# Windowed attention on one core: value products in four array quadrants, score masks in eight 64x32 tiles, and new instruction orders

### What is the reference?

```python
# per layer; x is (16, 128, 128); 16 heads of 64, windows of 32 queries
q, k, v = split(shift_tokens(x) @ Wqkv, 3)        # 128 -> 3 * 1024
q, k = rotary(l2norm(q) * qs), rotary(l2norm(k) * ks)
sim  = q @ k.T * 8                                # a window sees itself and the one before
sim  = where((i < j) | (i > j + 32) | (j < 0), -max, sim)
out  = softmax(sim) @ v                           # (16 heads, 128, 64)
x    = concat_heads(out) @ Wo + x                 # 1024 -> 128
x    = (a * gelu(gate)) @ W2 + b2 + x             # a, gate = layernorm(shift_tokens(x)) @ W1 + b1
```

### Which lines change?

`attend` takes all 16 heads of a step in one block in place of two blocks of eight. The two heads of a pair still come from rows 64s of the array, but columns 64o now belong to head pairs `2e + o`, so four neighbouring products use the four 64x64 quadrants. The outputs of s = 0 go to `bank_o`, those of s = 1 to a turn `o` of the product ring, and `oT` and the rows of `wo` are laid out to match. `scores` adds its masks by eight products, each from 64 rows to 32 columns, in place of two of 128 by 128. The lists of all engines are reordered; `project`, the second transpose of probabilities and the feed-forward move to later pieces.

```diff
-        T_ORDER = [("p1", -2), ("x", 1), ("k0", 0), ("p0", -1), ("q0", 0), ("q1", 0), ("k1", 0), ("p1", -1),
-                   ("x", 2), ("q0", 1), ("k0", 1), ("p0", 0), ("q1", 1), ("n0", -2), ("n1", -2), ("k1", 1)]
+        T_ORDER = [("x", 1), ("q0", 0), ("p0", -1), ("k0", 0), ("q1", 0), ("n0", -4), ("n1", -4), ("p1", -1),
+                   ("k1", 0), ("x", 2), ("q0", 1), ("q1", 1), ("p0", 0), ("k0", 1), ("k1", 1), ("p1", 0)]
-        A_ORDER = [("m0", -4), ("m1", -4), ("q1", 0), ("k1", 0), ("v1", 0), ("v0", 0), ("q0", 1), ("k0", 1),
-                   ("q1", 1), ("k1", 1), ("v0", 1), ("v1", 1), ("q0", 2), ("k0", 2)]
+        A_ORDER = [("v1", -1), ("q1", 0), ("k1", 0), ("o", -2), ("v0", 0), ("v1", 0), ("q0", 1), ("k0", 1),
+                   ("m0", -4), ("m1", -4), ("q1", 1), ("k1", 1), ("o", -1), ("v0", 1), ("q0", 2), ("k0", 2)]
...
             def copy_o(q, d, g):
-                act.wait_ge(O_filled, 2 * (2 * q + d) + g + 1)
-                act.activation(oT[:, d % 2, PG * g:PG * (g + 1), :], bank_o[:, :].rearrange("p (a n) -> p a n", a=PG),
-                               ACT.Copy).then_inc(O_copied, 1)
+                b = AR.bank("o", q, d)
+                act.wait_ge(A_filled[b], AR.after("o", q, d))
+                ins = act.activation(oT[:, d % 2, PG * g:PG * (g + 1), :],
+                                     [bank_o, bank_a[b]][g][:, :].rearrange("p (a n) -> p a n", a=PG), ACT.Copy)
...
             def scores(q, d):
...
-                for s in range(2):
-                    pe.matmul(bank_s[s][:, :], ident_b[:, :], smask[:, :], start=True, stop=False, skip_group_check=True)
+                pe.matmul(bank_s[0][:, 0:1], ident_b[:, :], ident_b[:, 0:1], start=True, stop=True, skip_group_check=True)
+                for i in range(P // WINDOW):
+                    queries = slice(WINDOW * i, WINDOW * i + WINDOW)
+                    for s in range(2):
+                        r = slice(64 * s, 64 * s + 64)
+                        m = 64 * s + WINDOW * min(i, 1)
+                        pe.matmul(bank_s[s][queries, :], ident_b[r, m:m + WINDOW], smask[r, :], start=True, stop=False,
+                                  skip_group_check=True)
...
-            def attend(q, d, g):
+            def attend(q, d):
...
-                for p in range(PG):
-                    c = HD * (PG * g + p)
+                for e in range(G * PG // 2):
                     for i, (queries, _) in enumerate(SEGMENTS):
                         for s in range(2):
-                            r = slice(64 * s, 64 * s + 64)
-                            ins = pe.matmul(bank_o[r, P * p + queries.start:P * p + queries.stop], rows[s][i][:, c:c + HD],
-                                            pT[r, g, p, queries], start=True, stop=True)
-                ins.then_inc(O_filled, 1)
+                            for o in range(2):
+                                p = 2 * e + o
+                                ins = pe.matmul([bank_o, bank_a[b]][s][64 * o:64 * o + 64, P * e + queries.start:P * e + queries.stop],
+                                                rows[s][i][:, HD * p:HD * p + HD], pT[64 * s:64 * s + 64, p // PG, p % PG, queries],
+                                                start=True, stop=True)
+                ins.then_inc(A_filled[b], 1)
...
                 if on(q, 1):
-                    product_v(q, 1, 1)
...
+                    product_v(q, -1, 1)
...
-                    attend(q, -1, 0)
...
-                    attend(q, -1, 1)
...
+                    attend(q, -1)
                 if on(q, -2):
                     project(q, -2, 0)
```

More of the change, by code:

```diff
@@ L219, in gated_stack @@
         P_normed = sem("probs_normed")
-        O_filled = sem("o_filled")
         O_copied = sem("o_copied")
@@ L386, in load_wo @@
             def load_wo(layer):
-                w = w_o[ds(layer, 1), :, :].rearrange("a (c p) n -> p (a c) n", p=P)
-                sp.dma_start(wo[:, :, :], w).then_inc(w_ol, 16)
+                w = w_o[ds(layer, 1), :, :].rearrange("a (e o s d) n -> o s d (a e) n", o=2, s=2, d=HD)
+                for o in range(2):
+                    for s in range(2):
+                        sp.dma_start(wo[HD * o:HD * o + HD, PG * s:PG * s + PG, :], w[o, s]).then_inc(w_ol, 16)
             def load_w1(layer):
@@ L422, in slot_v @@
                 par = d % 2
-                for b, name in AR.latest(["v0", "v1"], q, d):
-                    sp.wait_ge(A_read[b], 2 * AR.after(name, q, d))
+                b = AR.bank("v1", q, d)
+                sp.wait_ge(A_read[b], 2 * AR.after("v1", q, d))
                 for s in range(2):
@@ L544, in body @@
             def body(q):
[L545 to L550, removed]
                 if on(q, 0):
@@ L560, in body @@
                     add_q(q, 0, 1)
+                if on(q, -4):
+                    ln_rsqrt(q - 2)
                 if on(q, 0):
@@ L570, in body @@
                     add_q(q, 1, 0)
+                if on(q, -4):
+                    add_bias(q - 2)
                 if on(q, 1):
@@ L582, in body @@
                     add_k(q, 1, 1)
-                if on(q, -2):
-                    ln_rsqrt(q - 1)
                 if on(q, 1):
@@ L588, in body @@
                     scale_k(q, 1, 1)
+                if on(q, 1):
+                    rsqrt_q(q, 1, 1)
+                if on(q, 2):
+                    add_q(q, 2, 0)
             for q in range(Q_FIRST, Q_LOOP[0]):
@@ L742, in copy_o @@
             def copy_o(q, d, g):
-                act.wait_ge(O_filled, 2 * (2 * q + d) + g + 1)
-                act.activation(oT[:, d % 2, PG * g:PG * (g + 1), :], bank_o[:, :].rearrange("p (a n) -> p a n", a=PG),
-                               ACT.Copy).then_inc(O_copied, 1)
+                b = AR.bank("o", q, d)
+                act.wait_ge(A_filled[b], AR.after("o", q, d))
+                ins = act.activation(oT[:, d % 2, PG * g:PG * (g + 1), :],
+                                     [bank_o, bank_a[b]][g][:, :].rearrange("p (a n) -> p a n", a=PG), ACT.Copy)
+                if g == 0:
+                    ins.then_inc(O_copied, 1)
+                else:
+                    ins.then_inc(A_read[b], 2)
             def copy_xn(q):
@@ L770, in body @@
             def body(q):
+                if on(q, -1):
+                    copy_v(q, -1, 1)
+                if on(q, 1):
+                    copy_x(q, 1)
+                if on(q, -1):
+                    softmax_exp(q, -1, 0, 0)
+                if on(q, -1):
+                    softmax_exp(q, -1, 0, 1)
+                if on(q, 0):
+                    square(q, 0, 1, 0)
+                if on(q, -1):
+                    softmax_exp(q, -1, 1, 0)
+                if on(q, 0):
+                    copy_q(q, 0, 0)
+                if on(q, 0):
+                    square(q, 0, 1, 1)
+                if on(q, -2):
+                    copy_o(q, -2, 0)
+                if on(q, -2):
+                    copy_o(q, -2, 1)
+                if on(q, -1):
+                    softmax_exp(q, -1, 1, 1)
+                if on(q, 0):
+                    copy_v(q, 0, 0)
+                if on(q, 0):
+                    copy_k(q, 0, 0)
+                if on(q, 0):
+                    copy_q(q, 0, 1)
+                if on(q, 0):
+                    copy_v(q, 0, 1)
+                if on(q, -4):
+                    copy_xn(q - 2)
+                if on(q, 1):
+                    square(q, 1, 0, 0)
+                if on(q, 0):
+                    copy_k(q, 0, 1)
+                if on(q, 1):
+                    square(q, 1, 0, 1)
                 if on(q, -4):
@@ L774, in body @@
                     gelu(q - 2, 0)
-                if on(q, 1):
-                    copy_x(q, 1)
+                if on(q, 2):
+                    copy_x(q, 2)
                 if on(q, -4):
                     gelu(q - 2, 1)
[L779 to L814, removed]
                 if on(q, 0):
                     softmax_exp(q, 0, 0, 0)
+                if on(q, 1):
+                    square(q, 1, 1, 0)
                 if on(q, 0):
@@ L819, in body @@
                 if on(q, 1):
-                    square(q, 1, 1, 0)
-                if on(q, 1):
                     square(q, 1, 1, 1)
-                if on(q, 1):
-                    copy_k(q, 1, 0)
                 if on(q, 1):
@@ L828, in body @@
                     softmax_exp(q, 0, 1, 0)
[L829 to L832, removed]
+                if on(q, -1):
+                    copy_o(q, -1, 0)
+                if on(q, -1):
+                    copy_o(q, -1, 1)
                 if on(q, 1):
@@ L836, in body @@
                     softmax_exp(q, 0, 1, 1)
-                if on(q, -2):
-                    copy_xn(q - 1)
+                if on(q, 1):
+                    copy_v(q, 1, 0)
+                if on(q, 1):
+                    copy_k(q, 1, 0)
                 if on(q, 1):
                     copy_k(q, 1, 1)
-                if on(q, 0):
```

(158 more changed lines are left out.)

### What does the profiler show before the change?

One profiled execution on the slowest core, in us unless ns is written; L12 is line 12 of the kernel. 1 busy time (PEld: TensorE's weight loads), 2 busy tenths in 40 slices (PEclk: granted clock), 3 DMA queues, 4 the chain that ended last, 5 costly groups with the idle time before them and its releaser, 6 DMA issues.

```text
span 2007.9 us, 77949 instructions
## 1 busy us (share of the span) xinstructions
PE 1866.8 (93%) x29236; PEld 1376.9 (69%) x29332; DVE 1554.0 (77%) x3205; ACT 1534.0 (76%) x5067; POOL 1452.7 (72%) x1094
## 2 busy tenths in 40 slices
PE   4886899999999999999999999999999999999996
PEld 3564677677677677777776776776776776776775
DVE  3775887887878878878878878778778878788873
ACT  2443787887887888888888788888878878878874
POOL 1003877877877877878878878878788788778771
PEclk9787999999999999999999999999999999999998
DMA  5000101102101102101112111011111011111011
GB/s 157 11 1 11 33 24 33 31 21 63 52 21 31 31 21 73 42 25 27 31 31 63 42 31 31 22 42 52 42 31 31 21 47 47 42 31 31 22 34 33
DMA packets 53461, 73.58 MB, mean 37 GB/s; under 512 B 9217, under 2 KB 22683, under 8 KB 53281
## 3 DMA queue, kind: packets, MB, share of 16 engines
q1 hardware_dynamic: 52236, 71.66, 13.0%
q10 hardware_dynamic: 1172, 1.21, 0.2%
HBM read 21.46 MB, written 1.05 MB: 11 GB/s over the span
## 4 chain that ended last, share of the span: by engine, by line
PE 58%; DVE 19%; issue 18%; ACT 3%; POOL 1%; DVEq 1%; ACTq 0%; POOLq 0%
PE bank L1450 16%; PE bank L1507 14%; PE bank L1431 10%; PE bank L1546 7%; PE bank L1520 6%; DVE rope_u L1076 5%; PE bank L1483 3%; DVE ss L1085 3%; DVE xn L1150 2%; DVE rope_t L1074 2%; ACT sq L700 2%; DVE probs L1116 1%; ACT oT L744 1%; DVE st L1135 1%; DVE pT L1109 1%
## 5 line engine op out<-in xcount | busy, mean ns | idle before, releaser
L727 ACT ACTIVATE probs<-bank,nb,rs 128x64 f32<-128x64 f32 x1536 | 609.5, 447 | 9.0 <-DVE nb L1102 4.6
L1450 PE MATMUL bank<-wqkv,xsT 128*128 128x512 f32 x1152 | 589.5, 614 | 21.7 <-ACT sq L700 13.1
L509 POOL TENSOR_TENSOR qr<-rope_t,rope_u 128x512 f32<-128x512 f32 x192 | 250.1, 1303 | 196.7 <-ACT sq L700 196.7
L727 ACT ACTIVATION_READ_ACCUMULATOR probs<-bank,nb,rs 128x1 f32 x1536 | 382.2, 249 | 0.0
L1074 DVE TENSOR_TENSOR rope_t<-bank,tabs 128x512 f32<-128x512 f32 x384 | 263.7, 687 | 135.8 <-PE bank L1450 135.0
L521 POOL TENSOR_TENSOR rs<-ss,neghalf 128x8 f32<-128x8 f32 x192 | 315.7, 1644 | 56.6 <-DVE ss L1088 51.2
L516 POOL TENSOR_TENSOR k<-rope_t,rope_u 128x512 f32<-128x512 f32 x192 | 279.8, 1457 | 65.8 <-ACT sq L700 65.8
L533 POOL TENSOR_TENSOR rs<-ss,neghalf 128x8 f32<-128x8 f32 x192 | 314.9, 1640 | 0.0
L1507 PE MATMUL bank<-pT,xp 64*64 64x32 f32 (+1 forms) x3072 | 306.8, 228 | 0.0
L1507 PE MATMUL bank<-pT,xpT 64*64 64x32 f32 (+1 forms) x6144 | 304.5, 217 | 1.9 <-issue 1.9
L700 ACT ACTIVATE sq<-bank 128x512 f32<-128x512 f32 x384 | 221.5, 609 | 97.6 <-DVE rope_u L1076 97.4
(11 more groups left out here) (151 smaller groups left out, 3208.3 us busy)
## 6 DMA issues: line engine op xcount, KB each, us to landing
xpT<-xp SPq DMA_DIRECT2D x384, 128.0 KB, 2.4
wqkv<-in_L_ffn_Wqkv SPq DMA_DIRECT2D x36, 256.0 KB, 2.9
wo<-in_L_ffn_Wo SPq DMA_DIRECT2D x6, 512.0 KB, 3.9
ctx_g<-in_ctx SPq DMA_DIRECT2D x4, 512.0 KB, 4.9
w<-in_L_ffn_W SPq DMA_DIRECT2D x6, 341.0 KB, 2.9
mask_r<-in_mask_BxS_fk ACTq DMA_DIRECT2D x1, 1024.0 KB
out<-x SPq DMA_DIRECT2D x4, 256.0 KB, 3.5
w<-in_L_ffn_W SPq DMA_DIRECT2D x6, 128.0 KB
```

Of the source, the lines that this page charges most:

```text
L509: pool.tensor_tensor(qr[:, g, :], tc_[:, 0, :], uc[:, 0, :], ALU.add).then_inc(summed, 1)
L727: ins = act.activation(probs[:, g, p, s, :], bank_s[s][:, c:c + SLOTS], ACT.Exp, bias=nb[:, g, p, s:s + 1], scale=rs[:, par, g, 0, h:h + 1 ...
L1450: pe.matmul(bank_a[b][:, :], xsT[:, d % 2, :], rhs, start=True, stop=True).then_inc(A_filled[b], 1)
```

### How fast was the old version?

| | before |
|---|---|
| median of 3 runs, us | 2001.98 (2001.89 to 2098.77) |
| the profiled execution's own time, us | 2009.67 |
| its span in the trace, us | 2007.9 |
| PE busy | 1866.8 us, 93% |
| PEld busy | 1376.9 us, 69% |
| DVE busy | 1554.0 us, 77% |
| ACT busy | 1534.0 us, 76% |
| POOL busy | 1452.7 us, 72% |

### What did the forecast say?

TensorE was taken to bound the layers, busy 35.98 of 37.26 us a period. Taking off 3.1 us of work, with idle time growing to 1.8, gave 34.7 us, 122 us less over 48 periods: 1880 us expected, range 1815 to 1985.

### Did it help?

The edit saved 2.8% of the run time.

| | before | after |
|---|---|---|
| median, us | 2004.56 (4 runs, 2001.89 to 2098.77) | 1947.72 (4 runs, 1945.96 to 1948.34) |
| ratio after to before | | 0.9719, 95% interval 0.9700 to 0.9739 |
| span of the profiled execution, us | 2007.9 | 1945.9 |
| an ordinary period (two steps), us | 37.25 | 35.14 |
| the period over each of five changes of layer, us | 37.2 to 37.3 | 42.0 to 43.6 |

The kernel is 2.8% faster, 57 us; 122 us were forecast, and 1948 us lies inside the range given. The run of 2098.77 us is a slow one and counts in no ratio; a fourth run of before, 2007.14 us, moved its median from 2001.98. The periods are distances between the starts of the one-column product in front of `attend`.

The account below looks back on a forecast made before the run.

Parts of the forecast that it names:

- The value products nearly halve, 1.45 us a step.: Value products in `attend`: four quadrants in turn take them from 3.04 us a step to about 1.6, 1.45 less.
- The argument from the scores: Scores run at under 12 ns a record, which speaks against serial weight loads causing the value products' 29 ns.
- The masks save 0.1 us a step.: Score masks: eight tiles together take perhaps 0.3 us in place of about 0.4 for two full products.
- TensorE's work in a period falls from 35.98 to 32.9 us.: TensorE's busy time in two steps: savings on value products and masks take off 3.1 us.
- Idle time grows only to 1.8 us a period, so the period is 34.7.: TensorE's idle time in two steps grows from 1.3 to about 1.8 us, giving a period of 34.7 us.
- The gain of an ordinary period, times 48.: Whole kernel: 2.55 us less a period, 48 times, makes 122 us.
- The rival that the prediction feared most: Mask tiles run serially and value products gain nothing: 1.2 us a step more, about 2117 us; chance of slower overall 0.11.
- The milder rival: Engine lists: the new orders wait more than the blocks save; no size or chance of its own given.

### Why the time fell by 57 us and not by 122

**The main cause of the gain is the value products in four quadrants, and the main cause of its falling short is five stalls, one at each change of layer, that cost 38 us.** A step's block of value products takes 1.53 us in place of twice 1.52. With the quadrants put back to two (and the layout of `wo` with them), the kernel took 2051 us and was 2.2% slower than before; its block took 2.92 us, its ordinary period 37.13 us in place of 35.14. The Trainium skill (TensorEngine Tiling (Array Packing), Key Properties) says that different tiles can load weights and multiply in parallel; the trace agrees, 96 records in 1.53 us on four quadrants and in 2.92 on two.

Point by point:

- *The value products nearly halve, 1.45 us a step.* Right: 1.5 us against the old blocks, 1.39 against two quadrants in the new order. The argument from the scores, whose records follow each other every 12 ns or less, bore out: value records in four quadrants take 16 ns each, in two 30.
- *The masks save 0.1 us a step.* Under-sized: with the masks put back alone the kernel took 1956.6 us, and the timeline gives 0.21 us a step: 0.53 us from the first full mask to the first score, where the prediction had about 0.4, and 0.32 with tiles, where it had 0.3.
- *TensorE's work in a period falls from 35.98 to 32.9 us.* The sum came out, 32.90, but in part by luck. With the value products back in two quadrants a period's busy time was 35.12 us, so by the busy rows the quadrants took off 2.22 us and not 2.9; the masks took off 0.45 and not 0.2 (33.35 with full masks); the other 0.4 came with the new orders and the single block, to which the prediction gave nothing.
- *Idle time grows only to 1.8 us a period, so the period is 34.7.* It grew to 2.2, and the period is 35.14. This term was 0.4 us too small, 21 us over 48 periods. Most of the growth came with the new orders: with the value products in two quadrants it was 2.0 already.
- *The gain of an ordinary period, times 48.* **This step failed.** The prediction took one period for all of them and put the changes of layer at nothing. Five periods, one at each change of layer, are 6.8 to 8.4 us longer than the rest, 38.3 us together. TensorE waits there 27.8 us (five times 5.6) for copies of the values that SyncE issues behind the last weight load of the old layer; the other 10.5 us are what lasts past the wait, where the granted clock is 0.50 at first and the value block takes 2.72 us in place of 1.53. With those copies issued ahead of the weight loads, and nothing else changed, the kernel took 1907.9 us (4.9% under before) and no long period was left.

The account: 48 ordinary periods at 2.11 us less are 101 us; 38 go at the changes of layer; 63 are left, and the spans of the two profiled executions differ by 62. The medians differ by 57, as the profiled run of before was 5 us above its median.

The rival that the prediction feared most, mask tiles one after another and value products that gain nothing, did not come: the block halved, and eight tiles and the one-column product take 0.32 us where two full products take 0.53. The milder rival, that the new orders wait more than the blocks save, was the one to follow up. In an ordinary period the new orders with two quadrants do wait more, 2.01 us against 1.28, but have 0.86 us less busy time (0.45 of it from the masks), so the period is about the old one (37.13 against 37.25); the loss lies at the changes of layer. What was missed could be read ahead of any run: the diff sets the attention of a pair's second step directly behind the feed-forward of the pair before it, and SyncE's list, which the diff left in its order, makes that step's copies wait for that same feed-forward at each change of layer. Before, these copies landed with, by estimate, 0.9 us to spare.

Why TensorE waits more in ordinary periods is read from the traces; no run took one of these waits away. TensorE's waits in one ordinary period of after (line, what ended them, us, times, longest):

```profile
PE bank L1457 <- DVE uT L1166: 0.7, 1, 0.7
PE bank L1457 <- ACT xp L707: 0.5, 1, 0.5
PE bank L1457 <- issue: 0.5, 1, 0.5
PE bank L1547 <- DVE xm L1133: 0.3, 1, 0.3
```

The first three are q, k and v products, which want a turn of the two-bank ring. Two of them wait for its readers, the gated feed-forward on VectorE and the copy of the values on ScalarE; for the third the trace names no cause. With the value block back at two quadrants the wait for ScalarE's copy was 0.2 us in place of 0.5, and that for VectorE 0.9 in place of 0.7. Two blocks of 2.92 us in place of 1.53 are 2.78 us more, but the period was only 1.99 longer, so 0.8 us of what the blocks save come back as pauses elsewhere. The rows show 0.22 of it as idle (2.23 against 2.01); the rest stands as busy time, because the modelled ends of products reach over short pauses (four transposes of probabilities that have 0.43 us to the next start there have 0.74 here). That ScalarE's share of the chain went from 3% to 28% points the same way but does not show the cause.

### What carries over to other kernels?

After a reorder of one engine's list, take each wait that it now meets earlier and follow it into the lists that were not reordered, a DMA queue's above all, and at the rare places (a change of layer, a reload) as well as in the loop's body. A period taken from the middle of a loop says nothing about those places; eight periods with one of them do. Small products from 64 rows to 64 columns are worth laying out so that neighbours go round all four quadrants: here a block of 96 records went from 2.92 us to 1.53.

### What did the runs show of the hardware?

- A wait of 5.65 us on TensorE cost more than itself: the granted clock was 0.50 behind it, the value block took 2.72 us in place of 1.53, and the five long periods were on average 2.1 us longer than their waits explain. With two quadrants in place of four the block behind such a wait took 5.3 us in place of 2.92, and the long periods exceeded the ordinary ones by about 3 to 4.5 us more than their waits.
- Records of small float32 products with 64 rows: 11.4 ns each for scores (1.46 us for 128 on eight tiles of 64x32), 16 ns for value products on four quadrants (1.53 for 96), 30 ns on two (2.92 for 96).
- Two row groups that write to different partitions of one bank were as fast as with a bank each, on two quadrants: 2.92 us both.
- Eight masks of 64 rows to 32 columns, each with 512 moving columns, took 0.22 us together from the first of them to the first score.
